# Value product of the third key block in slot 1 of the next step, probability halves given out anew

**Profiler page.** How to read it: one execution, slowest core, us unless ns; L and a number is a source line. 1 busy time by engine, 2 the same in 40 slices (tenths; PEclk the granted TensorE clock), 3 DMA queues, 4 the chain that set the end, 5 groups by cost and what they waited for, 6 DMA issues and landing times. The chain is left out here.

```text
span 1232.9 us, 22795 instructions
## 1 busy us (share of the span) xinstructions
PE 1187.2 (96%) x8356; PEld 1006.9 (82%) x8356; DVE 737.4 (60%) x1560; ACT 483.2 (39%) x988; POOL 676.0 (55%) x948
## 2 busy tenths in 40 slices
PE   5799999999999999998999999999999999999998
PEld 4466767666666666587999999999999999999987
DVE  7877788888888877666433333333433333335876
ACT  2155454545455555543333323333333323233321
POOL 3335342626262631587666655566676665557773
PEclk9999999999999999999999999999999999999999
DMA  5876746555555554443121122131211221224635
GB/s 132 257 240 185 237 121 155 140 151 147 145 154 138 154 138 97 163 152 109 61 70 60 65 70 69 63 114 61 70 60 61 69 65 65 70 77 137 204 118 169
DMA packets 83678, 148.36 MB, mean 120 GB/s; under 512 B 9951, under 2 KB 61044, under 8 KB 79598
## 3 DMA queue, kind: packets, MB, share of 16 engines
q1 hardware_dynamic: 65664, 111.38, 31.3%
q0 software_dynamic: 7936, 26.34, 6.4%
q10 hardware_dynamic: 9968, 9.19, 2.3%
HBM read 93.57 MB, written 53.61 MB: 119 GB/s over the span
## 5 line engine op out<-in xcount | busy, mean ns | idle before, releaser
L1783 POOL TENSOR_TENSOR al<-hid,ah 128x384 fp32r<-128x384 f32 (+1 forms) x168 | 179.7, 1070 | 204.9 <-DVE ah L1630 204.9
L1594 ACT ACTIVATE fc<-ps,b_fc 128x384 f32<-128x384 f32 (+1 forms) x192 | 115.4, 601 | 441.3 <-PE ps L80 437.4
L1737 DVE SCALAR_TENSOR_TENSOR gated<-ps,b_gate,fc 128x384 f32<-128x384 f32 (+1 forms) x192 | 123.3, 642 | 208.6 <-PE ps L80 207.1
L902 DVE TENSOR_REDUCE mx<-ps 128x2 f32<-128x256 f32 (+3 forms) x256 | 206.6, 819 | 29.0 <-PE ps L486 27.5
L486 PE MATMUL ps<-kst,qst 65*128 65x256 f32 (+2 forms) x512 | 146.1, 367 | 4.7 <-DMA kst<-qk_parts 4.7
L662 ACT ACTIVATE probs<-ps 128x512 f32<-128x512 f32 (+1 forms) x256 | 122.9, 542 | 55.2 <-PE ps L504 53.4
L1724 DVE TENSOR_TENSOR o_sb<-ps,b_proj 128x256 f32<-128x256 f32 x80 | 33.9, 424 | 156.2 <-PE ps L80 145.7
L654 ACT ACTIVATE probs<-ps 128x256 f32<-128x256 f32 (+1 forms) x128 | 62.6, 490 | 127.6 <-PE ps L498 126.6
L1557 ACT ACTIVATE hid<-gated 128x384 f32<-128x384 f32 (+1 forms) x192 | 102.8, 535 | 16.2 <-POOL al L1783 8.8
L80 PE MATMUL ps<-xh,wg_hi 128*128 128x384 f32 (+1 forms) x384 | 103.5, 351 | 0.3 <-DVE gated L1737 0.3
L80 PE MATMUL ps<-xl,wg_hi 128*128 128x384 f32 (+1 forms) x384 | 103.0, 349 | 0.0
(11 more groups left out here) (213 smaller groups left out, 2498.0 us busy)
## 6 DMA issues: line engine op xcount, KB each, us to landing
qst<-qk_parts SPq DMA_DIRECT2D x62, 256.0 KB, 5.0
kst<-qk_parts SPq DMA_DIRECT2D x62, 256.0 KB, 5.4
qk_parts<-hilo SPq DMA_DIRECT2D x30, 512.0 KB, 4.2
slot_tokens<-zeros POOLq DMA_DIRECT2D x12, 816.0 KB, 6.2
rows<-slot_tokens SPq DMA_DIRECT2D x24, 384.0 KB, 3.9
slot_outputs<-o_sb SPq DMA_DIRECT2D x72, 128.0 KB, 1.7
raw<-in_wf SPq DMA_DIRECT2D x8, 1024.0 KB, 5.5
raw<-in_wg SPq DMA_DIRECT2D x8, 1024.0 KB, 7.2
```

The source lines that it names most:

```text
L902: V.reduce_max(mx[:, g % 2, 2 * pr:2 * pr + 2, i], both[:, :, 0:P * (i + 1)], AXX)\
L1594: A(fc[:, hc % 2, 0:width], ps[:, FC + hc % 2, 0:width], ACT.Identity, bias=b_fc[:, e, hc:hc + 1]).then_inc(fc_out, 1)
L1737: V.scalar_tensor_tensor(gated[:, hc % 2, 0:width], ps[:, GATE + hc % 2, 0:width], b_gate[:, e, hc:hc + 1], fc[:, hc % 2, 0:width], ALU.ad ...
L1783: G.tensor_tensor(al[:, at, 0:width], hid[:, hc % 2, 0:width], ah[:, at, 0:width].bitcast(F32), ALU.subtract).then_inc(al_done, 1)
```

**Timings so far.**

- time before, median of 3: 1233.86 us (1233.12 to 1236.34)
- time of the profiled execution: 1232.9 us (its span; no other time is given for it)
- TensorE busy: 1187.2 us, 96%
- VectorE busy: 737.4 us, 60%
- ScalarE busy: 483.2 us, 39%
- GpSimd busy: 676.0 us, 55%
- reductions of the maxima, L902, 256: 206.6 us, mean 819 ns
- value products, L515, 1024 matmuls: 93.8 us, mean 438 ns

**Task.**

```python
q = (x @ Wq.T + bq).reshape(b, t, h, dh).transpose(0, 2, 1, 3)   # k, v likewise
q, k = _apply_rope(q, cos, sin), _apply_rope(k, cos, sin)
scores = jnp.einsum('bhqd,bhkd->bhqk', q, k) / jnp.sqrt(jnp.float32(dh))
scores = jnp.where(causal[None, None, :, :], scores, -jnp.inf)
attn = jax.nn.softmax(scores, axis=-1)
out = jnp.einsum('bhqk,bhkd->bhqd', attn, v)
x = x + out.transpose(0, 2, 1, 3).reshape(b, t, c) @ Wo.T + bo
...                                        # then x = x + experts(layernorm(x))
```

**Change tried.** The value product of block 2 goes from slot 7 to slot 1 of the next step, right ahead of block 3's. Of the two halves of the probability buffer, blocks 0, 2 and 3 of a group now use one, and block 1 the other; the halves swap with each group. Block 3 lies in the first 128 columns of the half that block 0 has left. The number of finished value products that the first exponential of a block waits for changes with it.

```diff
--- before.py
+++ after.py
@@ -330,6 +330,15 @@
 
             return (3, 1) if b < BATCH else (2, 1)
 
+        def probs_of(t, j):
+
+            half = probs[:, (t + (j == 1)) % 2]
+            return half[:, :, 0:P] if j == TT - 1 else half[:, :, P * j:T]
+
+        def probs_free(t, j):
+
+            return 4 * t + (-2, 0, 1, 1)[j]
+
         SCATTER_NEXT = ((0, 5), (0, 6), (1, 3), (1, 4))
         SCATTER_LAST = ((2, 1), (2, 3), (2, 4), (2, 6))
 
@@ -512,7 +521,7 @@
 
                         wait(pe, v_out, 2 * (bt + 1))
                 for h in range(GH):
-                    last = mm(pvb[32 * h:32 * h + DH + 1, P * j:T], v_sb[:, bt % 2, j, GH * g + h, :], probs[:, j % 2, h, P * j:T],
+                    last = mm(pvb[32 * h:32 * h + DH + 1, P * j:T], v_sb[:, bt % 2, j, GH * g + h, :], probs_of(t, j)[:, h, :],
                               start=(j == 0), stop=(j == TT - 1))
                 last.then_inc(pv_done, 1)
 
@@ -611,10 +620,11 @@
                                 fill_in(pvb)
                         if second:
                             pass2(s - 2, (g - 2) % 4, u)
-                        if u in (3, 5, 7) and (not isinstance(b, int) or 0 <= s - 2 <= 31):
+                        if u in (3, 5) and (not isinstance(b, int) or 0 <= s - 2 <= 31):
                             pv(s - 2, b - (g < 2), (g - 2) % 4, (u - 3) // 2)
                         if u == 1 and (not isinstance(b, int) or 0 <= s - 3 <= 31):
-                            pv(s - 3, b - (g < 3), (g - 3) % 4, 3)
+                            for j in (2, 3):
+                                pv(s - 3, b - (g < 3), (g - 3) % 4, j)
                         if (g, u) in PIECES:
                             piece(b, g, u)
 
@@ -650,16 +660,16 @@
                 if u >= PAIRED:
                     wait(act, p2_done, tiles2(t, u, 0))
                     if pr == 0:
-                        wait(act, pv_done, 4 * t + j - 1)
-                    A(probs[:, j % 2, 2 * pr:2 * pr + 2, P * j:T],
+                        wait(act, pv_done, probs_free(t, j))
+                    A(probs_of(t, j)[:, 2 * pr:2 * pr + 2, :],
                       in_pairs(banks2(u)[0])[:, :, P * j - q0:T - q0], ACT.Exp,
                       scale=float(DH) ** -0.5).then_inc(exp_done, 1)
                     return
                 for hh in range(2):
                     wait(act, p2_done, tiles2(t, u, hh))
                     if pr == 0 and hh == 0:
-                        wait(act, pv_done, 4 * t + j - 1)
-                    A(probs[:, j % 2, 2 * pr + hh, P * j:T], ps[:, banks2(u)[hh], P * j - q0:T - q0], ACT.Exp,
+                        wait(act, pv_done, probs_free(t, j))
+                    A(probs_of(t, j)[:, 2 * pr + hh, :], ps[:, banks2(u)[hh], P * j - q0:T - q0], ACT.Exp,
                       scale=float(DH) ** -0.5).then_inc(exp_done, 1)
 
             def max_out(b, g):
```

**Outcome.** New time over old: 1.0059, so slower.

| | before | changed |
|---|---|---|
| device time, median (runs) | 1234.46 us (4) | 1240.57 us (4) |
| range | 1233.12 to 1236.34 | 1239.16 to 1242.84 |
| profiled execution, its span | 1232.9 us | 1239.16 us, span 1237.4 us |

The ratio is 1.0059, with a 95% interval of 1.0042 to 1.0075: the change costs 5 to 9 us.

What follows compares the result with a forecast made beforehand. TensorE was taken as the limit in attention, with VectorE last only at a step's turn. A mean loss of 0.3 us over 32 steps gave 1233.9 + 9.6 = 1243.5 us, range 1234.5 to 1250.

Steps and rivals of the forecast that it cites:

- The product fills a wait in slot 7: At the turn, block 2's value product occupies 0.56 us that TensorE would otherwise mostly wait through; removing it gains nearly nothing.
- It costs 0.44 to 0.56 us behind its neighbour in slot 1: In slot 1 the moved product comes after the wait, where TensorE has no slack, and costs 0.44 to 0.56 us.
- 0.3 us net for each of 32 steps: Mean loss per step over 32 steps, 9.6 us in all; a bound step was to lose about 0.35 us.
- ScalarE's relaxed waits: Exponentials waiting for fewer value products gain nothing, since TensorE works in order and their scores come after the awaited product.
- Slot 1 of the turn 1 to 2 is released by slot 7's reduction: In the step shown, slot 7's reduction ends at 421.52 us and releases slot 1's mask at 421.74.
- VectorE's 15 waits in some 20 steps: VectorE ended slot 1's wait 15 times in some 20 steps; the others should become bound too, but lose less.
- One wait at all four turns: Another engine comes last only at a step's turn: slot 1's scores wait until VectorE has reduced slot 7's.

**Why the prediction was right, and which of its steps were not.**

A turn is the stretch from the first-pass scores of a group's slot 7 to those of the next group's slot 1; a batch has four groups and so four turns. Distances are means over batches 2 to 6, in which a batch took 61.16 us before and 62.32 us changed.

The main cause: in slot 7 the value product of block 2 filled time in which TensorE has to wait for VectorE at the turn, and in slot 1 it comes behind that wait, where it costs 0.43 us. With the product left out altogether, a batch was 0.20 us shorter than in the kernel before and 1.36 us shorter than in the changed one. The net is 62.32 - 61.16 = 1.16 us a batch. With the last two reductions of a step (slots 6 and 7) cut to half their columns, in the kernel before and in the changed one, the same change saved 0.53 us a batch, and 5.7 us by the medians (1234.32 to 1228.60).

The forecast was 1243.5 us, 9.6 us slower; measured were 1240.57 us, 6.1 us slower by the medians. Point by point:

- The product fills a wait in slot 7, and its removal gains nearly nothing there. Right: the four turns of a batch became 0.23 us shorter together (0.00, 0.17, 0.01, 0.05). The size was too small: the forecast put 0.56 us for the product, from the distance to the next mask, and by itself it occupies 0.64 us (1.59 us to 0.95 from slot 7 to slot 0 in groups 1 and 2).
- It costs 0.44 to 0.56 us behind its neighbour in slot 1. Right in kind, and 0.01 us below the low end: 0.43 us in every group.
- 0.3 us net for each of 32 steps. Measured are 1.16 / 4 = 0.29 us. This sum came out partly by luck, by two errors that cancel: nothing was forecast of slot 2 of group 0, where 0.32 us a batch came back, and the turns were forecast to give more than the 0.06 us that they gave on average.
- ScalarE's relaxed waits are worth nothing. Right: with the new halves and waits but the product back in slot 7 the kernel took 1234.33 us beside 1235.16 us for the kernel before.
- Slot 1 of the turn 1 to 2 is released by slot 7's reduction in the kernel before, and VectorE's 15 waits in some 20 steps show how often. This step failed. In the step that was read, the reduction ended at 421.52 and the mask started at 421.74, 0.95 us after slot 0's mask, which is the bare length of slot 0: TensorE was not held. Halving the reduction left that turn at 2.53 us (2.54 before). A gap of 0.28 us on the weight-load row stands there too, where the profile names "issue". The 15 waits count the masks of slots 0 to 3, not slot 1's alone: in the timeline 7 of them stand at slot 1, 5 of these in group 2, and none at slot 1 of groups 3 and 0. What the reduction did hold in the kernel before were the transposes of the maxima in slot 0 of group 3, 0.35 us a batch, which the forecast did not look at.
- One wait at all four turns. This failed too: they have three. At 1 to 2 it is slot 1's mask on slot 7's reduction; at 2 to 3 and 3 to 0 it is the transposes of the maxima in slot 0, which need the same reduction (and at 3 to 0 also slot 0's mask on slot 6's reduction); at 0 to 1 it is the transposes of `xn` in slot 7 on `xnT_lo`. The waits view shows the first, and the second at 2 to 3, for batches 2 to 6 (who waited for whom: us in total, times, longest). First before, then changed; L534 and L543 are the transposes of the maxima.

```profile
PE ps L534 <- DVE mx L902: 0.8, 5, 0.2
```

```profile
PEld ps L484 <- DVE mx L912: 5.8, 11, 0.8
PE ps L543 <- DVE mx L912: 4.0, 5, 0.8
PE ps L484 <- DVE mx L912: 1.6, 5, 0.3
```

The PE row is the one to read: in the kernel before, matmuls waited for a reduction in these five batches only in the transposes, 0.8 us in all, and in the changed one 5.6 us (4.0 + 1.6). At 3 to 0 the wait is split into gaps too short for this view. There the two reductions of slots 6 and 7 run to 332.74 us, slot 0's mask starts behind the first of them and the transposes of the maxima behind the second; with both reductions halved this turn fell from 2.58 to 1.98 us. The timeline of the changed kernel:

```profile
330.38 2.36 DVE L912 TENSOR_REDUCE mx<-ps 128x2 f32<-128x1024 f32 x2
...
331.67 0.28 PE L484 MATMUL ps<-later_bf,ident_bf 128*128 128x128 bf16 x2
...
332.88 0.27 PE L543 MATMUL ps<-consts_sb,mx 128*16 128x128 f32 x1
```

The third wait is in the timelines of turn 0 to 1, first before, with the product ahead of the transposes, then changed, with a wait in its place:

```profile
281.92 0.63 PE L515 MATMUL ps<-probs,v_sb 128*17 128x256 f32 x8
...
282.47 0.66 PE L521 MATMUL ps<-consts_sb,xn 128*128 128x128 f32 x4
```

```profile
282.82 0.69 DVE L885 TENSOR_TENSOR xnT_lo<-ps,xnT_hi 128x512 fp32r<-128x512 f32 x1 [0.25 <-ACT xnT_hi L693]
...
283.56 0.66 PE L530 MATMUL ps<-consts_sb,xn 128*128 128x128 f32 x4 [0.48 <-DVE xnT_lo L885]
```

The 0.32 us that slot 2 of group 0 gave back are of the same kind, on ScalarE: its transposes wait for the `hT` copy, on the row of weight loads 0.52 us before and 0.20 us changed, and slot 1's extra 0.43 us ran into that slack. The matmul row has this wait in the kernel before alone (first line, batches 2 to 6).

```profile
PE ps L521 <- ACT hT L701: 1.0, 5, 0.2
```

```profile
333.85 0.20 PEld L521 LDWEIGHTS ps<-consts_sb,hn 128*128 128x128 f32 x2 [0.52 <-ACT hT L701]
```

```profile
336.14 0.31 PEld L530 LDWEIGHTS ps<-consts_sb,hn 128*128 128x128 f32 x3 [0.20 <-ACT hT L711]
```

The steady cost of 8 x 1.16 = 9.3 us is above the 6.1 us between the medians and at the upper end of the interval (0.42% to 0.75%, 5 to 9 us). In the two traces batches 0 and 1 account for most of the shortfall: they took 111.53 us before and 109.77 changed, 1.8 us less where 2 x 1.16 = 2.3 us more were due. Half of these 4.1 us came in slot 2 of batch 1 (2.93 us to slot 3 before, 0.86 changed), where VectorE waits for the load of the next input and holds TensorE's next scores. First before, then changed:

```profile
88.78 1.41 DVE L775 BATCH_NORM_STATS2 stats<-x_in 128x6 f32<-128x256 f32 x4 [2.06 <-DMA x_in<-in_x]
```

```profile
86.71 1.41 DVE L785 BATCH_NORM_STATS2 stats<-x_in 128x6 f32<-128x256 f32 x4 [0.41 <-DMA x_in<-in_x]
```

This part varies: over the seven traces of this study batches 0 and 1 took 108.58 to 113.79 us. The landing is not its only source. In the longest of them, the kernel before with halved reductions, the granted TensorE clock over 88 to 98 us was 0.66, where it was 1.00 in the two traces above. Whole runs vary with the clock too: of 31 runs of the kernel before, the fastest took 1230.95 us at a mean granted clock of 0.998 and the slowest 1243.9 us at 0.986. It does not explain the cost of the change, as its mean is 0.994 for these 31 runs and for the four of the changed kernel. Whether the changed kernel is favoured in batches 0 and 1 on average, or by chance in its profiled execution, stays open. So the forecast of 9.6 us met the steady batches (9.3) better than the whole kernel (6.1).

**What to carry to other kernels.**

Work of the bounding engine that stands just ahead of a wait for another engine is nearly free there, as far as the wait is the longer of the two, and the same work behind the wait costs its time. Before work is moved, take for each place what the instruction after the gap waits for, and by how much the other engine is late without the work; a gap labelled with a releaser on the weight-load row is not yet a wait, and the distance between the same two instructions at a turn without the wait tells whether it is. With both reductions shortened and the product moved the kernel was 0.42% faster than before, while either alone brought nothing or a loss: where an engine's filler is moved away, what it waited for has to be shortened with it.

**What the runs showed of the hardware that was not expected.**

A product of 256 columns and four heads occupied 0.64 us by itself (slots 7 of groups 1 and 2 became 0.64 us shorter without it, 1.59 to 0.95 us, and slot 0 of group 2 became 0.64 longer than its bare 0.95 with it), and 0.43 us in slot 1 right ahead of block 3's, which has the same form and 128 columns. So 0.21 us fall away where two such products stand side by side. What they are is not shown; one reading is a cost of entering and leaving this kind of product. The four heads' products go to four bands of 32 output partitions with 17 columns of weights each. The Trainium skill, "TensorEngine Tiling (Array Packing)", section Key Properties, has it that changing the tiling mode drains TensorE; the 0.21 us would agree with such a cost at each group, but no run here changed the mode alone, so the drain itself is not shown.

Halving a reduction from 1024 to 512 elements took it from 1.22 to 0.69 us. In the changed kernel that was worth 62.32 - 60.24 = 2.08 us a batch with VectorE busy less than nine tenths of a batch (52.45 of 62.30 us). The Trainium skill, "Perfetto Trace Analysis", section Optimizing Scalar/DVE Operations, advises breaking up instructions where an engine isn't saturated and yet causes gaps on others. That a shorter last reduction helps agrees with it; here columns were left out, and a split into two was not tried.
